# Attention scores issued twice, spare matmuls between two stages, and one group's loads moved, in a mixture-of-experts and attention layer

### What is the reference?

```python
x = x + 0.5 * ffn(layernorm(x), Wg, We, be)          # 8 experts, top 2, gates from a softmax
x = x + attn(layernorm(x), Wq, bq, ..., Wo, bo)
x = x + 0.5 * ffn(layernorm(x), Wg, We, be)

# attn: 16 heads of 16, S = 1024, D = 256, float32
Q, K, V = x @ Wq.T + bq, x @ Wk.T + bk, x @ Wv.T + bv
Q, K = rope(Q), rope(K)
scores = where(causal, Q @ K.T / sqrt(16), -1e9)
out = (softmax(scores) @ V) @ Wo.T + bo
```

### What does the change do?

`FILLERS` gives, for places in the interleaving of the first stage's end with the first group's maxima, how many spare matmuls (128 by 128 weights, 512 columns, expert weights as data) TensorE issues into a bank whose contents are not read; 23 in all. `TWICE` makes `pe_score` issue a score matmul twice into the same bank, the second overwriting the first with the same values: for the first 4 rows of group 0, all 12 of group 7, and the first 2 of the others. The semaphore is raised by the second. `sp_load_qk(sp, 2)`, the loads of the third group's queries and keys, moves from ahead of the group loop to behind the DMA issues of group 0's second half of maxima.

```diff
--- before.py
+++ after.py
@@ -107,6 +107,8 @@
 
 
 QUERY_TILES = (0, 3, 1, 2)
+FILLERS = {4: 3, 12: 1, 13: 2, 14: 1, 15: 2, 16: 3, 17: 2, 18: 2, 19: 2, 20: 1, 21: 1, 22: 1, 23: 1, 24: 1}
+TWICE = {0: 4, ALL_GROUPS - 1: 12}
 
 
 def tile_place(t):
@@ -988,9 +990,10 @@
             self.dve_combine(dve, s, own, u, 3, 0)
             self.dve_combine(dve, s, own, u, 3, 1)
 
-    def fill(self, tail, maximum, turn):
+    def fill(self, tail, maximum, turn, filler=lambda n: None):
 
         for place, item in enumerate(FILL):
+            filler(FILLERS.get(place, 0))
             for stage, at in TAIL_AT.items():
                 if at == place and stage in tail:
                     tail[stage](UNITS - 1)
@@ -1099,6 +1102,8 @@
         s = self.b
         b, hg = divmod(g, GROUPS)
         self.sp_load_maxima(sp, g, 1)
+        if g == 0:
+            self.sp_load_qk(sp, 2)
         if g < ALL_GROUPS - 3:
             self.sp_load_qk(sp, g + 3)
         if g > 0:
@@ -1281,6 +1286,15 @@
             return
         pe.wait_ge(s.maxed, (g - back) * MT + user + 1)
 
+    def pe_filler(self, pe, n):
+
+
+
+        m = self.mem
+        pe.wait_ge(self.a.acc_set, 2 * UNITS)
+        for _ in range(n):
+            pe.matmul(self.b.psS[1], m.We[0][:, 0, 0:P], m.We[0][:, 0, 0:512], start=True, stop=True)
+
     def pe_turn_maxima(self, pe, g, j):
 
         m, s = self.mem, self.b
@@ -1317,8 +1331,10 @@
             pe.wait_ge(s.m_loaded[j], self.M_LOADS * (g + 1))
         c, Q, K = min(c0, 256), m.Q[g % BUFFERS], m.K[g % BUFFERS]
         head = HEADS[h]
-        pe.matmul(self.small_bank("score", row)[:, c:512], K[half_of(head), head % PAIRS, kt * P:(kt + 1) * P],
-                  Q[half_of(head), j, head % PAIRS, c:512], start=True, stop=True).then_inc(s.scores, 1)
+        for _ in range(2 if r < TWICE.get(g, 2) else 1):
+            ins = pe.matmul(self.small_bank("score", row)[:, c:512], K[half_of(head), head % PAIRS, kt * P:(kt + 1) * P],
+                            Q[half_of(head), j, head % PAIRS, c:512], start=True, stop=True)
+        ins.then_inc(s.scores, 1)
 
     def pe_weigh(self, pe, g, r):
 
@@ -1558,7 +1574,6 @@
             self.sp_load_maxima(sp, 0, 0)
             self.sp_store_qk(sp, UNITS - 1, 1)
             self.sp_wait_projected(sp, UNITS - 1)
-            self.sp_load_qk(sp, 2)
             for g in range(ALL_GROUPS):
                 self.sp_step_b(sp, g)
                 if g == ALL_GROUPS - 2:
@@ -1576,7 +1591,7 @@
             for u in range(-2, UNITS):
                 self.pe_step_a(pe, u)
             self.fill(self.pe_tail(pe), lambda g, item: self.pe_max(pe, g, item),
-                      lambda g, j: self.pe_turn_maxima(pe, g, j))
+                      lambda g, j: self.pe_turn_maxima(pe, g, j), lambda n: self.pe_filler(pe, n))
             n_stages, v_stages = self.pe_front(pe)
             for g in range(ALL_GROUPS):
                 front = self.front((n_stages, v_stages), g)
```

### What did one profiled run look like?

How to read it: one execution, slowest core, us unless ns; L and a number is a source line. 1 busy time by engine, 2 the same in 40 slices (tenths; PEclk the granted TensorE clock), 3 DMA queues, 4 the chain that set the end, 5 groups by cost and what they waited for, 6 DMA issues and landing times.

```text
span 564.0 us, 8562 instructions; the slowest of 8 cores (555.7 to 564.0 us)
## 1 busy us (share of the span) xinstructions
PE 517.8 (92%) x2880; PEld 339.9 (60%) x2880; DVE 439.2 (78%) x1245; ACT 257.1 (46%) x593; POOL 189.7 (34%) x244
## 2 busy tenths in 40 slices
PE   1889999999886989999999999999899899999997
PEld 0568888888654444445444454544344678788885
DVE  3798997986869977899999988888412788787864
ACT  4430533313233247687878686868555331213000
POOL 6113264271977262333343313121124031302111
PEclk9999999999967579899999999989858999999999
DMA  7611116058786774252835341015100220201010
GB/s 217 183 38 42 35 53 172 19 169 126 214 173 148 140 103 71 43 93 45 166 52 84 56 81 23 2 23 155 22 0 1 60 78 1 74 2 37 2 46 29
DMA packets 28796, 43.41 MB, mean 77 GB/s; under 512 B 4232, under 2 KB 20464, under 8 KB 27984
## 3 DMA queue, kind: packets, MB, share of 16 engines
q1 hardware_dynamic: 28368, 42.76, 34.3%
q0 software_dynamic: 384, 0.10, 0.1%
HBM read 25.58 MB, written 16.91 MB: 75 GB/s over the span
## 4 chain that ended last, share of the span: by engine, by line
PE 67%; DVE 14%; POOL 6%; issue 5%; ACT 3%; DMA 3%; SPq 2%; POOLq 0%; DVEq 0%
PE ps_upper L492 20%; PE ps_lower L492 15%; PE ps_upper L1336 10%; PE ps_upper L1320 9%; DVE ps_lower L1205 8%; PE ps_lower L1306 7%; POOL Qop L1128 2%; ACT W L1269 2%; DMA Qop<-mT 1%; PE ps_lower L480 1%; PE ps_upper L480 1%; PE ps_lower L1414 1%; SPq L1083 1%; DMA rawE<-in_L_ffn_We_dram 1%; POOL V L1151 1%
## 5 line engine op out<-in xcount | busy, mean ns | idle before, releaser
L1205 DVE CUSTOM_DVE_ANT_0 ps_lower<-ps_lower,mask 128x128 f32<-128x128 f32 (+7 forms) x256 | 186.8, 786 | 32.9 <-PE ps_lower L1306 31.9
L1269 ACT ACTIVATE W<-ps_upper 128x512 f32<-128x512 f32 (+3 forms) x384 | 160.5, 499 | 62.2 <-PE ps_upper L1320 61.1
L1306 PE MATMUL ps_lower<-Kop,Qop 64*128 64x512 f32 (+2 forms) x384 | 114.3, 416 | 11.2 <-DVE mx L1205 8.9
L1320 PE MATMUL ps_upper<-Qop,Kop 64*128 64x512 f32 (+2 forms) x384 | 118.2, 441 | 5.0 <-DMA Qop<-mT 3.8
L1188 POOL TENSOR_SCALAR_AFFINE_SELECT W<-W 128x512 f32<-128x512 f32 x64 | 40.6, 634 | 172.2 <-ACT W L1269 172.2
L1320 PEld LDWEIGHTS ps_upper<-Qop,Kop 64*128 64x128 f32 x384 | 60.8, 196 | 62.2 <-ACT W L1269 45.9
L492 PE MATMUL ps_lower<-We,xTa 128*128 128x512 f32 x384 | 93.6, 398 | 0.0
L492 PE MATMUL ps_upper<-We,xTc 128*128 128x512 f32 x384 | 92.8, 398 | 0.0
L1336 PE MATMUL ps_upper<-W,V 128*32 128x512 f32 (+3 forms) x768 | 86.4, 542 | 1.6 <-POOL W L1188 0.8
L1306 PEld LDWEIGHTS ps_lower<-Kop,Qop 64*128 64x128 f32 x384 | 63.0, 202 | 33.4 <-DVE mx L1205 25.9
L492 PEld LDWEIGHTS ps_lower<-We,xTa 128*128 128x128 f32 x384 | 71.6, 189 | 16.5
(11 more groups left out here) (140 smaller groups left out, 568.4 us busy)
## 6 DMA issues: line engine op xcount, KB each, us to landing
q_split<-part SPq DMA_DIRECT2D x16, 256.0 KB, 2.9
k_split<-part SPq DMA_DIRECT2D x16, 256.0 KB, 3.7
Qop<-q_split SPq DMA_DIRECT2D x16, 256.0 KB, 6.2
Kop<-k_split SPq DMA_DIRECT2D x16, 256.0 KB, 7.5
Xa<-in_L_attn_x_dram SPq DMA_DIRECT2D x4, 512.0 KB, 4.9
rawE<-in_L_ffn_We_dram SPq DMA_DIRECT2D x8, 256.0 KB, 6.3
x<-acca SPq DMA_DIRECT2D x4, 512.0 KB, 4.3
v<-V SPq DMA_DIRECT2D x4, 512.0 KB, 5.2
```

The source lines that it names most:

```text
L1205: dve.tensor_tensor_reduce(tile, tile, m.mask[:, S - w:S], 1.0, LOWEST, ALU.add, ALU.max, m.mx[:, column:column + 1]).then_inc(s.maxed, 1)
L1269: act.activation(m.W[r % SLOTS][:, HEADS[h], c0:512], self.small_bank("score", row * HG + h)[:, c0:512], ACT.Exp, scale=float(DK) ** -0.5) ...
L1306: ins = pe.matmul(s.psM[:, to:to + cols], m.Q[n][half_of(h), item // HALF, h % PAIRS, qt % 4 * P:(qt % 4 + 1) * P], m.K[n][half_of(h), h % ...
L1320: pe.matmul(self.small_bank("score", row)[:, c:512], K[half_of(head), head % PAIRS, kt * P:(kt + 1) * P], Q[half_of(head), j, head % PAIRS ...
```

### What were the times without the change?

| | us |
|---|---|
| median of 3 runs | 567.3 (565.84 to 569.68) |
| the profiled execution | 565.71 |
| its span on the slowest core, core 1 | 564.0 (all cores 555.7 to 564.0) |
| TensorE busy | 517.8 (92%) |
| VectorE busy | 439.2 (78%) |
| ScalarE busy | 257.1 (46%) |
| GpSimd busy | 189.7 (34%) |

### What was predicted before the run?

VectorE was taken to set the pace in the steady groups, with TensorE on the chain where the clock is down. 567.3 - 4 (between the stages) - 6 (last group) + 2 (steady groups) = 559.3 us, 551 to 569 in 8 of 10 cases.

### What happened to the run time?

New time over old: 1.0278, so slower.

The changed kernel takes 581.3 us (median of 4 runs, 579.24 to 582.26) against 566.6 us of the kernel before on the same chip: a ratio of 1.0278, 95% interval 1.0233 to 1.0323, where the two medians alone give 1.026. It is 14.8 us slower. All times and ratios of this document leave out executions in which the cores of one die ran long at a lower granted clock than the others. The profiled execution took 581.74 us, the span on its slowest core, core 1, is 580.0 us, and the eight cores lie between 571.7 and 580.0 us.

The account below looks back on a forecast made before the run.

Parts of the forecast that it names:

- the first group's maxima transfer gains 2 us from the moved loads: Between the stages: without the third group's loads beside it, the 4.28 us maxima transfer should near 1.78 us, 2 us less.
- VectorE gates the maxima between the stages: Between the stages: VectorE, busy 7.82 of 10 us, still gates; of 20 half-clock microseconds only 2 us come back.
- priced at 0.24 us: Upper bound for one spare matmul at full clock, from five maxima matmuls in 1.19 us; nearly all fall in TensorE's waits.
- the last group gives back up to 7.4 us of clock: Last group: 15 us at half speed give back up to 7.4; 48 second scores cost at most 11.5, mostly in waits.
- the steady groups lose 2 us in all: Steady groups: 8 extra matmuls each, at most 1.9 us a group, in slack except at the group's start.
- minus 4 (between the stages): Between the stages: 2 us of clock back and 2 us less for the maxima's transfer.
- minus 6 (last group): Last group: net saving of 6 us after the second scores' cost, if the clock holds.
- plus 2 (steady groups): Steady groups: 2 us added in all by the extra matmuls.
- The other side that the prediction named: Last group's clock falls anyway, steady second scores delay maxima over 1 us a group: near 575 us; slower by over 1%, 0.12.

### Why was the prediction wrong?

The prediction said 559.3 us (551 to 569), 1.3% faster; the kernel was 2.8% slower, 581.3 us against 566.6 us. Two parts of the change made it so, each about half. The largest single cost is the moved loads, which put the next group's maxima behind 3.1 MB of loads on the same queue: with the loads put back the changed kernel took 572.0 us, 1.2% over the kernel before (564.5 us on that chip) instead of 2.8%. The rest is the extra matmuls: added alone to the kernel before, the 23 spare ones cost 5.1 us and the second scores 2.8 us.

**That the first group's maxima transfer gains 2 us from the moved loads: next to nothing gained there, and blind to the next transfer.** The first step that failed is this one: it priced only the transfer that the loads were moved away from and put their effect on the next one at nothing. In the kernel before, SyncE issued the third group's queries and keys, the first group's second maxima, the fourth group's loads and the next maxima well apart (start us, us; the first of the issues for each):

```profile
191.03 1.22 SPq L1068 DMA_DIRECT2D Qop<-q_split  x2
...
199.84 2.80 SPq L1083 DMA_DIRECT2D Qop<-mT  x4
206.60 1.25 SPq L1068 DMA_DIRECT2D Qop<-q_split  x2
...
217.77 17.17 SPq L1083 DMA_DIRECT2D Qop<-mT  x8
```

In the changed kernel both groups' loads are issued in a row, and the next maxima behind both. SyncE's queue in the changed kernel (start us, us):

```profile
208.33 2.74 SPq L1086 DMA_DIRECT2D Qop<-mT  x4
211.12 1.24 SPq L1071 DMA_DIRECT2D Qop<-q_split  x2
...
218.73 1.18 SPq L1071 DMA_DIRECT2D Qop<-q_split  x2
222.53 29.54 SPq L1086 DMA_DIRECT2D Qop<-mT  x8
```

The DMA engines moved 3.23 MB from 205 to 245 us, at a share of 0.8 or more nearly without a break from 213 to 237 us, and some 120 GB/s from 213 to 239 us. The maxima, four transfers of 4 KB, were issued from 222.53 us on. In the packet records of this core's trace their 32 packets of 512 bytes were moved between 237.6 and 238.9 us, side by side with the last 8 KB packets of the loads, which end at 239.0 us. TensorE went on at 240.62 us. Who waited for whom between 226 and 243 us (us in total, times, longest):

```profile
ACT W L1274 <- PE ps_upper L1335: 12.7, 3, 11.2
DVE ps_lower L1210 <- PE ps_lower L1320: 11.6, 2, 11.3
...
PE ps_upper L1335 <- DMA Qop<-mT: 10.5, 1, 10.5
```

ScalarE and VectorE have idle times of the same size behind TensorE's 10.5 us: the whole core stops. The Trainium skill, page "DMA: Bandwidth & Descriptors", section "Queues, rings and completion order", says that on each DMA engine the descriptors of one issuer's queue are taken in ring order; the trace agrees, the transfers landing 15.82 us after the last of them was issued, at the end of the block. Two runs pin it: with the loads moved and nothing else changed TensorE waited 7.3 us on the slowest core and the kernel took 570.8 us against 564.5 us; with the whole change but the fourth group's loads issued behind the next maxima, seven cores did not wait, one waited 0.7 us, and it took 573.1 us. Whether the maxima would come through sooner on another issuer's queue, no run tried. As for the 2 us: with the loads moved alone, the distance from the first group's second maxima to the next maxima shrank by 0.6 us in the median of the cores; in the changed kernel it is 14.1 us, and 14.2 us with the loads put back, so that the move gained nothing there. The wait behind the loads differs from core to core, 3.4 to 10.5 us in the changed kernel, and the slowest core decides the metric.

**That VectorE gates the maxima between the stages, so that the spare matmuls cost nothing and give back 2 us of clock: the second step that failed.** First, the clock did not come back. It is 0.50, which is 1.2 GHz, from 182 to 206 us with the spare matmuls as it is from 178 to 200 us without. It fell after TensorE had done nothing from 178 to 180 us, where it waited for VectorE's negated maxima, and no spare matmul stands in that wait. Over the whole stretch between the first group's two transfers of maxima it is at the lower level on all eight cores before and on six of them in the changed kernel. What came back came behind it: from there to the next maxima the clock of every core of before fell again, to be at the lower level for 2.5 to 10.2 us, 5.1 in the median; in the changed kernel it did so on one core alone, and neither in the median with the second scores alone, but for 3.4 us with the spare matmuls alone. That fits the distance to the next maxima, which shrinks from 16.0 to 14.1 us, and it would be the second scores' doing rather than the spare matmuls'. Second, VectorE gated the maxima by little. In the kernel before, TensorE and VectorE took turns in the chain of waits:

```profile
185.07 1.23 PE ps_lower L1306 x2
186.32 1.23 DVE ps_lower L1205
187.67 0.79 PE ps_lower L1306
```

VectorE needed about 1.2 us for a 1024-column tile and TensorE at the lower clock 1.2 us for its matmuls. With one spare matmul between two tiles, TensorE alone is on the chain:

```profile
188.51 1.15 PE ps_lower L1320 x2
189.66 0.72 PE ps_upper L1296
```

A tile now takes 1.15 + 0.72 = 1.87 us, and VectorE shows the gap (its last value, idle before it):

```profile
189.70 1.23 DVE L1210 CUSTOM_DVE_ANT_0 ps_lower<-ps_lower,mask 128x1024 f32<-128x1024 f32 x1 [0.98 <-PE ps_lower L1320]
191.57 1.23 DVE L1210 CUSTOM_DVE_ANT_0 ps_lower<-ps_lower,mask 128x1024 f32<-128x1024 f32 x1 [0.58 <-PE ps_lower L1320]
```

The spare matmul was priced at 0.24 us, from a row at the full clock, and took 0.72 us. With all 23 added alone to the kernel before, the stretch between the first group's two transfers of maxima took 24.2 us instead of 19.0 and the kernel 569.6 us instead of 564.5; without the 14 late ones it was 18.5 us and 567.2 us. So the late ones lengthen the stretch by 5 us, of which some 2 us come back behind it, and the 9 early ones cost 2.7 us by themselves. With either, the cores start this stretch 2.3 us later and need 1.6 us more from the last transfer of maxima to the end, where the clock is at the lower level for 17.1 of 40 us instead of 11.9 (medians of the cores). What of this is due to the early ones, and how, stays open.

**That the last group gives back up to 7.4 us of clock and, less what the second scores cost, a net of 6: the clock does rise, but both sizes are off.** The clock does stay up longer. On core 1 it is at the lower level for 17 us at the last group's first wait in the kernel before and for about 7 us in the changed one. But core 1 was the extreme of before: over the same 40 us of the last group its clock was 0.74, and that of the eight cores 0.85 in the median, 0.89 after the change. The rise from 0.85 to 0.89 is worth about 1.6 us of 40 (0.04 times 40), not 7.4, and the 48 second scores eat more: four score matmuls of 512 columns, two of them seconds, hold TensorE for 1.14 us of the timeline where the clock is down. From the last transfer of maxima to the end the cores took 160.1 us instead of 158.4 in the median. That alone would not prove it, since with spare matmuls alone it was 160.0 us, at a lower clock. But with the second scores alone, where the lower level held for 6.8 us of the 40 instead of 11.9, which should give back some 2.5 us, it was 159.6 us: an estimate of 3 to 4 us for the 48, from these medians. The prediction read the half-clock time from the slowest core of one execution and took it for all.

**That the steady groups lose 2 us in all: right in kind and size.** With the second scores alone a steady group takes 28.1 us instead of 27.6, and from the fourth transfer to the last the cores need 168.2 us instead of 166.6 in the median.

**The sum.** The forecast's minus 4 (between the stages), minus 6 (last group) and plus 2 (steady groups) stand against these changes of the cores' medians between issues of maxima: plus 5.8 us between the stages and minus 1.9 behind it, plus 6.2 at the two groups' loads, plus 1.6 in the steady groups, plus 1.7 from the last transfer on, and plus 2.1 ahead of the first. The three parts alone, moved loads, spare matmuls and second scores, cost 6.3, 5.1 and 2.8 us over 564.5 us, together 14.2 us, near the 14.8 us of the whole; by the ratios it is 2.1% against 2.8%, so that part of it may come only from the parts together. The other side that the prediction named, extra matmuls at the lower clock in the last group and over 1 us for each steady group, was not how it went; the two large costs were in no sentence of it.

### What carries over to other kernels?

A small transfer that others wait for must not be issued behind large ones on the same queue: when a load is moved, list what is issued behind its new place and when that is wanted, not only what it moved away from. A spare matmul is free only where TensorE has slack at the clock that it will really run at, and is to be priced from rows at that clock. Here the clock fell at a wait in which no spare matmul stood; whether one inside that wait would have held it up, no run tried. Read a gain by clock from all cores, since the slowest core of one execution can show nearly twice the loss of the median, here 0.26 against 0.15.

### What did the runs show of the hardware?

The granted clock stayed at the lower level while TensorE's rows were full. Stretches of the kernel after, 2 us each (length, TensorE busy, granted clock, DMA share, GB/s):

```profile
176.00:178.00 2.00, 1.92 (x10) 1.00 0.00 0
178.00:180.00 2.00, 0.00 (x0) 1.00 0.41 112
180.00:182.00 2.00, 1.72 (x6) 0.73 0.08 29
182.00:184.00 2.00, 2.00 (x5) 0.50 0.90 264
...
206.00:208.00 2.00, 2.00 (x19) 0.50 0.00 0
208.00:210.00 2.00, 1.75 (x17) 0.95 0.01 2
```

The level fell at about 181 us, behind TensorE's pause of 177.9 to 180.3 us, and did not rise until 208 us, though from 182 us on these rows show TensorE 1.84 to 2.00 of 2 us busy, with matmuls of 64 rows and spare ones of 128 rows in turn. What made it rise at 208 us no run here isolates; in the kernel before it rose at 200 us, also right behind a block of 16 weigh matmuls. There it was down again soon, where TensorE had waited 2.5 us for the transfer of maxima (same columns, kernel before):

```profile
208.00:210.00 2.00, 2.00 (x10) 0.50 0.99 213
```

A lone spare matmul of 512 columns among matmuls of another shape took 0.72 us of the chain at that level, and two in a row 1.15 us, so the second added 0.43 us (start us, us, kernel after):

```profile
181.96 1.15 PE ps_upper L1296 x2
...
187.79 0.72 PE ps_upper L1296
```

The Trainium skill, page "TensorE: Matmul & The Clock Gate", section "Part 1: The HAM clock gate", gives 426.7 ns from start to start for back-to-back ones of this size at 1.2 GHz; the trace agrees for the second of two, and for a lone one among others the measured 0.72 us decides. In the kernel after, the weight load of a spare matmul stands 0.44 us idle ahead of itself for nothing that the profile shows, and so does that of the maxima matmul behind it; that the change of shape costs this was not isolated (start us, us, idle before it):

```profile
187.72 0.29 PEld L1296 LDWEIGHTS ps_upper<-We 128*128 128x128 f32 x1 [0.44 <-issue]
187.72 0.79 PE L1296 MATMUL ps_upper<-We 128*128 128x512 f32 x1
...
188.44 0.50 PEld L1320 LDWEIGHTS ps_lower<-Kop,Qop 64*128 64x128 f32 x2 [0.44 <-issue]
```
